# A Householder tridiagonalisation rebuilt around the product of A with the unscaled column

## The edit

A step multiplies A by the unscaled column x, as soon as A is updated, in place of by u. Products with u follow by a correction, since u differs from x in one entry. VectorE makes u as a column, and the factor h becomes a product of two reciprocals, alpha and eta, with no half_x and no denominator to add up. ScalarE takes the sign and the root, copies the row, the column and a second row scaled by eta, and in each step takes two parts of the input statistics, first all totals and then all squares, with one operation for all means between. TensorE's products have 128 columns in each step, with no shrinking, and one matmul of 256 columns at the end of a step replaces five of 128. The diagonal is computed at the end, from alpha, eta and the products, by four small operations of VectorE, in place of by a matmul with ones.

```diff
 def householder(k):          # TensorE
-    nc.tensor.matmul(banks[7][:, 0:2], x_wide, ident[:, t:N + 1:N - t], start=True, stop=True).then_inc(s_ready, 1)
+    nc.tensor.matmul(banks[7][:, 0:2], x_wide, base[:, t:N + k + 1:N - 1], start=True, stop=True).then_inc(s_ready, 1)
     if t + 1 < N:
-        nc.tensor.matmul(banks[0][:, t + 1:N], x_wide, ident[:, t + 1:N], ...).then_inc(xb_ready, 1)
-    keep_clock(1, B[5])
-    pe.wait_ge(u_ready, k + 1)
+        nc.tensor.matmul(banks[0][:, 0:N], x_wide, ident[:, 0:N], ...).then_inc(xb_ready, 1)
+        if k:
+            pe.wait_ge(taken, taken_by(k - 1, ETA_ROW))
+        nc.tensor.matmul(banks[3][:, 0:N], x_wide, minus_ident[:], ...).then_inc(xb_ready, 1)
     pe.wait_ge(a_ready, k + 1)
-    nc.tensor.matmul(banks[1][:, live(k)], u_c.to_broadcast([N, N]), A[:, live(k)], ...).then_inc(pb_ready, 1)
-    nc.tensor.matmul(banks[2][:, 0:1], A[:], u_c, start=True, stop=True).then_inc(p_ready, 1)
-    keep_clock(4, B[5])
+    nc.tensor.matmul(banks[2][:, 0:N], x_wide, A[:], start=True, stop=True).then_inc(yrow_ready, 1)
+    if t + 1 < N:
+        nc.tensor.matmul(banks[4][:, 0:1], A[:], x_c, start=True, stop=True).then_inc(ycol_ready, 1)
+        pe.wait_ge(u_ready, k + 1)
+        nc.tensor.matmul(banks[1][:, 0:N], S_(UC).to_broadcast([N, N]), A[:], ...).then_inc(p_ready, 1)
+    idle(IDLE_BEHIND)
...
 # ScalarE, in each step
-    two_sigma(k) <- Sqrt, half_x(k) <- Abs, S_(ST) <- Copy
+    nc.scalar.activation(minus_sign(k), banks[7][:, 0:1], ACT.Sign).then_inc(sigma_ready, 1)
+    nc.scalar.activation(sigma(k), banks[7][:, 1:2], ACT.Sqrt).then_inc(sigma_ready, 1)
+    ...
+    statistic(2 * k)
+    ...
+        nc.scalar.activation(eta_row[:, t + 1:N], banks[3][:, t + 1:N], ACT.Copy,
+                             scale=eta[:, t:t + 1]).then_inc(taken, 1)
+    statistic(2 * k + 1)
...
+def reflector(k):            # VectorE, new
+    dve.wait_ge(sigma_ready, 2 * k + 2)
+    n_s = step(V.tensor_tensor(minus_s, minus_sign(k), sigma(k), ALU.mult))
+    n_ut = step(V.scalar_tensor_tensor(out=minus_ut, in0=minus_sign(k), scalar=sigma(k), in1=x_t, ...))
+    dve.wait_ge(hv, n_s)
+    V.scalar_tensor_tensor(out=S(UC), in0=ident[:, t:t + 1], scalar=minus_s, in1=column(k), ...).then_inc(u_ready, 1)
+    n_al = step(V.reciprocal(alpha[:, t:t + 1], minus_s))
+    dve.wait_ge(hv, n_ut)
+    n_eta = step(V.reciprocal(eta[:, t:t + 1], minus_ut))
+    dve.wait_ge(hv, n_al)
+    n_xa = step(V.tensor_tensor(S(XA), S(XM), alpha[:, t:t + 1], ALU.mult))
+    n_am = step(V.tensor_tensor(S(AM), below[:, t:t + 1], alpha[:, t:t + 1], ALU.mult))
+    dve.wait_ge(hv, n_xa)
+    n_hx = step(V.tensor_tensor(S(HX), S(XA), eta[:, t:t + 1], ALU.mult))
+    dve.wait_ge(taken, taken_by(k, ROW))
+    dve.wait_ge(yrow_ready, k + 2)
+    n_uy = step(V.tensor_tensor_reduce(out=wB[:, t:N], in0=banks[2][:, t:N], in1=u_row(k)[:, t:N], ..., accum_out=uyB[:, t:t + 1]))
+    dve.wait_ge(hv, n_hx)
+    step(V.tensor_tensor(S(HXA), S(HX), alpha[:, t:t + 1], ALU.mult))
+    dve.wait_ge(ycol_ready, k + 1)
+    n_ya = step(V.scalar_tensor_tensor(out=S(YA), in0=banks[4][:, 0:1], scalar=S(AM), in1=nudge[:, t + 1:t + 2], ...))
+    return n_uy, n_ya
+
+def update(k, n_uy, n_ya):   # VectorE, new; below_of(t) is one 128x1 operation
+    dve.wait_ge(hv, n_ya)
+    V.scalar_tensor_tensor(out=column(t), in0=S(HXA), scalar=uyB[:, t:t + 1], in1=S(YA), ...).then_inc(x_ready, 1)
+    dve.wait_ge(p_ready, k + 1)
+    n_z = step(V.scalar_tensor_tensor(out=S(Z_), in0=alpha[:, t:t + 1], scalar=uyB[:, t:t + 1], in1=banks[1][:, t:t + 1], ...))
+    dve.wait_ge(taken, taken_by(k, COLUMN))
+    n_w = step(V.tensor_tensor(S(W_), S(YA), S(ACOL), ALU.add))
+    step(V.scalar_tensor_tensor(out=A[:, live(k)], in0=banks[1][:, live(k)], scalar=S(HX), in1=A[:, live(k)], ...))
+    dve.wait_ge(hv, n_w)
+    n_v = step(V.scalar_tensor_tensor(out=S(V_), in0=S(HX), scalar=S(Z_), in1=S(W_), ...))
+    below_of(t)
+    dve.wait_ge(taken, taken_by(k, ETA_ROW))
+    dve.wait_ge(hv, n_v)
+    V.scalar_tensor_tensor(out=A[:, live(k)], in0=eta_row[:, live(k)], scalar=S(V_), in1=A[:, live(k)], ...).then_inc(a_ready, 1)
```

More of the change, by code:

```diff
@@ L22 @@
 REFINES = 3
+NUDGE = 1e-10
+IDLE_BEHIND = 256
 HELD = 4
@@ L67, in build @@
         adj = sb("adj", [N, N])
-        ident = sb("ident", [N, N + 1])
+        base = sb("base", [N, 2 * N])
+        ident, Um = base[:, 0:N], base[:, N:2 * N]
         ones = sb("ones", [N, N])
@@ L75, in build @@
         A = sb("A", [N, N])
-        uB = sb("uB", [N, 2, N])
-        UC = sb("UC", [N, N, 3])
-        Um = UC[:, :, 2]
+        rowsB = sb("rowsB", [N, 3 * N])
+        invB = sb("invB", [N, N, 2])
+        uyB = sb("uyB", [N, N])
+        nudge = sb("nudge", [N, N])
+        minus_below = sb("minus_below", [N, N])
         wB = sb("wB", [N, N])
@@ L187, in build, with sigma, minus_sign, u_row @@
         STEPS = N - 1
[L188 to L195, removed]
+        XM, XA, HX, YA, HXA, W_, Z_, V_, ACOL, UC, AM = range(10, 21)
+        def sigma(k):
             return sc[:, 26 + k % 2:27 + k % 2]
-        def half_x(k):
+        def minus_sign(k):
             return sc[:, 28 + k % 2:29 + k % 2]
+        def u_row(k):
+            at = (1 + k % 2) * N
+            return rowsB[:, at:at + N]
+        eta_row, minus_ident = m[0], UT
+        ROW, COLUMN, ETA_ROW = range(1, 4)
+        def taken_by(k, what):
+            return 1 + 3 * k + what
+        ETA, HV_STEP = 5, 15
+        def at_hv(k, what):
+            return HV_STEP * k + what
+        def column(k):
+            return base[:, N + k:N + k + 1]
+        alpha = invB[:, :, 0]
+        eta = invB[:, :, 1]
         def live(k):
-            return slice(k + 1, N)
+            return slice(k + 2, N)
         def S_(i):
@@ L277, in build @@
         out_dram = out.rearrange("b n d -> n b d")
-        STAT_LAG = 2
-        def stat_at(k):
-            return max(0, k - STAT_LAG) + sum(k > 10 * (e + 1) for e in range(BATCH - STEPS + STAT_LAG))
         @block.sync
@@ L476, in _, with x_total, x_means, x_square @@
             nc.scalar.activation(sc[:, 6:7], sc[:, 4:5], ACT.Sqrt).then_inc(rs_out, 1)
-            def x_statistics(b):
-                total, lower, at = ln[:, 0, b:b + 1], ln[:, 3, b:b + 1], X[:, b, :]
+            def x_total(b):
                 if b % (BATCH // X_CHUNKS) == 0:
                     act.wait_ge(x_in[b // (BATCH // X_CHUNKS)], 16)
[L483 to L487, removed]
-                                     accum_out=ln[:, 1, b:b + 1]).then_inc(stats_done, 1)
+                if b > 1:
+                    act.wait_ge(stats_done, b - 1)
+                nc.scalar.activation(QP[b % 2], X[:, b, :], ACT.Copy, accum_out=ln[:, 0, b:b + 1]).then_inc(stats_done, 1)
+            def x_means():
+                act.wait_ge(stats_done, BATCH)
+                nc.scalar.activation(ln[:, 3, :], ln[:, 0, :], ACT.Copy, scale=-1.0 / D).then_inc(stats_done, 1)
+                act.wait_ge(stats_done, BATCH + 1)
+            def x_square(b):
+                act.wait_ge(stats_done, BATCH + b)
+                nc.scalar.activation(QP[b % 2], X[:, b, :], ACT.Square, bias=ln[:, 3, b:b + 1],
+                                     accum_out=ln[:, 1, b:b + 1]).then_inc(stats_done, 1)
+            def statistic(n):
+                if n < BATCH:
+                    x_total(n)
+                else:
+                    if n == BATCH:
+                        x_means()
+                    x_square(n - BATCH)
+            act.wait_ge(yrow_ready, 1)
+            nc.scalar.activation(dB[:, 0:1], banks[6][:, 0:1], ACT.Copy).then_inc(taken, 1)
             for k in range(STEPS):
@@ L492, in _ @@
                 act.wait_ge(s_ready, k + 1)
[L493 to L497, removed]
-                if t + 1 < N:
[L499 to L505, removed]
+                nc.scalar.activation(minus_sign(k), banks[7][:, 0:1], ACT.Sign).then_inc(sigma_ready, 1)
+                nc.scalar.activation(sigma(k), banks[7][:, 1:2], ACT.Sqrt).then_inc(sigma_ready, 1)
+                if t + 1 < N:
+                    act.wait_ge(xb_ready, 2 * k + 1)
+                    nc.scalar.activation(u_row(k)[:, t + 1:N], banks[0][:, t + 1:N], ACT.Copy).then_inc(taken, 1)
+                    act.wait_ge(a_ready, k + 1)
+                    nc.scalar.activation(S_(ACOL), A[:, t:t + 1], ACT.Copy, scale=below[:, t:t + 1]).then_inc(taken, 1)
+                statistic(2 * k)
+                if t + 1 < N:
+                    act.wait_ge(xb_ready, 2 * k + 2)
+                    act.wait_ge(hv, at_hv(k, ETA))
+                    nc.scalar.activation(eta_row[:, t + 1:N], banks[3][:, t + 1:N], ACT.Copy,
+                                         scale=eta[:, t:t + 1]).then_inc(taken, 1)
+                statistic(2 * k + 1)
+            for n in range(2 * STEPS, 2 * BATCH):
+                statistic(n)
             act.wait_ge(ln_var, 1)
@@ L674, in keep_clock, with idle @@
```

(158 more changed lines are left out.)

37 lines of the change are left out of this document (16 added, 21 removed).

## What the kernel has to compute

```python
def _L0_gnn_ref(features, A, W1, b1, W2, b2):
    deg = jnp.sum(A, axis=0) + jnp.sum(A, axis=1) - jnp.diagonal(A)
    d_inv_sqrt = jnp.where(deg > 0, jax.lax.rsqrt(deg), 0.0)
    L_norm = d_inv_sqrt[:, None] * (jnp.diag(deg) - A) * d_inv_sqrt[None, :]
    _, U = jnp.linalg.eigh(L_norm)
    agg = jnp.einsum('mn,bnd->bmd', U.T, features)
    h = jax.nn.relu(agg @ W1 + b1)
    return jnp.einsum('nm,bmd->bnd', U, h @ W2 + b2)

h = jnp.maximum(_layernorm(x, axis=-1), 0.0)
x = x + _L0_gnn_ref(h, adj, ...)
h = jnp.maximum(_layernorm(x, axis=-1), 0.0)
x = x + _L1_gnn_ref(h, adj, ...)      # graph convolutions and LSTM windows
```

## Where the time went without the edit

| what | us |
|---|---|
| time, median of 3 runs | 1360.0 (1359.89 to 1366.04) |
| the profiled execution: time, span | 1349.57, 1347.7 |
| first root of the tridiagonalisation (ScalarE) | at 8.85 |
| stretch 61 to 343.3 (tridiagonalisation): VectorE busy, TensorE busy, ScalarE busy | 279.09, 271.32, 204.87 of 282.30 |
| stretch 346 to 475 (eigenvalues, eigenvectors): VectorE busy | 126.02 of 129 |
| stretch 475 to the end (mostly the layers): TensorE busy | 851.36 of 873 |

### Its profile

How to read it: one execution, slowest core, us unless ns; L and a number is a source line. 1 busy time by engine, 2 the same in 40 slices (tenths; PEclk the granted TensorE clock), 3 DMA queues, 4 the chain that set the end, 5 groups by cost and what they waited for, 6 DMA issues and landing times.

```text
span 1347.7 us, 28362 instructions
## 1 busy us (share of the span) xinstructions
PE 1255.6 (93%) x8489; PEld 1124.5 (83%) x8489; DVE 991.2 (74%) x4880; ACT 917.3 (68%) x3438; POOL 331.7 (25%) x1205
## 2 busy tenths in 40 slices
PE   8889999999776379999999999999999999999997
PEld 7778888888665368788989989989989889899897
DVE  9999999999999977766774565655645655645645
ACT  4677777777599302267957858768579588578575
POOL 0288888888886010000110000000000000000000
PEclk9999999999789679999999999999999999999999
DMA  9500000000000003300010000100100100100001
GB/s 265 128 2 2 1 2 2 2 2 2 1 1 1 0 1 95 94 1 1 1 31 0 16 16 0 31 0 0 31 0 0 31 0 0 31 0 16 17 1 33
DMA packets 43642, 28.99 MB, mean 22 GB/s; under 512 B 1520, under 2 KB 39440, under 8 KB 43536
## 3 DMA queue, kind: packets, MB, share of 16 engines
q1 hardware_dynamic: 43536, 27.81, 7.6%
HBM read 19.42 MB, written 8.39 MB: 21 GB/s over the span
## 4 chain that ended last, share of the span: by engine, by line
PE 70%; DVE 20%; ACT 3%; issue 2%; ACTq 0%; DVEq 0%
PE bank L894 14%; PE bank L884 11%; PE bank L889 9%; PE bank L897 8%; PE bank L674 7%; PE bank L814 2%; PE bank L866 2%; PE bank L687 2%; PE bank L858 2%; PE bank L822 2%; PE bank L681 2%; PE bank L852 2%; PE bank L829 2%; PE bank L837 2%; ACT BIG L615 1%
## 5 line engine op out<-in xcount | busy, mean ns | idle before, releaser
L615 ACT ACTIVATE BIG<-bank,bias 128x128 f32<-128x128 f32 (+2 forms) x544 | 226.8, 417 | 161.6 <-PE bank L897 102.1
L894 PE MATMUL bank<-spare,wT 128*128 128x256 f32 (+2 forms) x1408 | 311.3, 321 | 0.0
L615 ACT ACTIVATE PV<-bank,bias 128x256 f32<-128x256 f32 (+2 forms) x704 | 301.6, 431 | 0.0
L894 PEld LDWEIGHTS bank<-spare,wT 128*128 128x128 f32 x1408 | 234.8, 191 | 13.2
L884 PE MATMUL bank<-spare,wT 128*128 128x128 f32 (+2 forms) x1088 | 226.3, 319 | 4.1 <-DVE spare L1610 2.7
L1596 DVE TENSOR_TENSOR BIG<-BIG,PV 128x128 f32<-128x128 f32 (+2 forms) x192 | 63.0, 328 | 207.5 <-ACT BIG L615 207.4
L674 PE MATMUL bank<-ones 128*128 128x128 f32 x1350 | 213.6, 291 | 1.1 <-POOL ones L313 1.1
L884 PEld LDWEIGHTS bank<-spare,wT 128*128 128x128 f32 x1088 | 169.5, 191 | 19.2 <-DVE spare L1610 6.1
L674 PEld LDWEIGHTS bank<-ones 128*128 128x128 f32 x1350 | 174.7, 195 | 1.1 <-POOL ones L313 1.1
L897 PE MATMUL bank<-spare,wT 128*128 128x128 f32 (+2 forms) x768 | 169.7, 303 | 0.0
L889 PE MATMUL bank<-spare,wT 128*128 128x128 f32 (+2 forms) x768 | 141.7, 307 | 3.7 <-DVE spare L1608 1.2
(11 more groups left out here) (478 smaller groups left out, 2670.5 us busy)
## 6 DMA issues: line engine op xcount, KB each, us to landing
spare<-in_x SPq DMA_DIRECT2D x32, 256.0 KB, 3.9
out<-X SPq DMA_DIRECT2D x32, 256.0 KB, 2.4
spare<-in_L_gnn_Wih SPq DMA_DIRECT2D x4, 256.0 KB, 4.5
spare<-in_L_gnn_Whh SPq DMA_DIRECT2D x4, 256.0 KB, 4.4
W<-in_L_gnn_W SPq DMA_DIRECT2D x2, 64.0 KB, 3.1
Wg<-in_L_gnn_Wg SPq DMA_DIRECT2D x2, 64.0 KB, 2.6
adj<-in_adj SPq DMA_DIRECT2D x1, 64.0 KB, 1.8
X<-in_x SPq DMA_DIRECT2D x4, 0.5 KB, 17.6
```

The source lines that it names most:

```text
L615: last = nc.scalar.activation(gate_out[q][i][:, 0:T], gate(i, q, T), ACT.Tanh if q == GATE_G else ACT.Sigmoid, bias=bias[:, at:at + 1])
L894: last = nc.tensor.matmul(gate(i, q, T), wT[:, 0, p - 1, q * D:(q + 1) * D], xt, start=True, stop=(j == 0))
```

## Forecast, written ahead of the run

VectorE was taken to bound the 127 tridiagonalisation steps: 0.30 us less each, 38 us, plus two us at the leaf, with the diagonal costing as much; written as 1360 - 40 = 1320 us, between 1296 and 1338.

## Timing with the edit

The edit saved 2.7% of the run time.

The changed kernel takes 1323.12 us (median of 4 runs, 1322.99 to 1323.46) against 1359.95 us before (median of 4 runs, 1351.77 to 1366.04): a ratio of 0.9733, 95% interval 0.9682 to 0.9785. The profiled executions differ by less than the medians, 1347.7 against 1321.1 us of span, 26.6 us: the profiled execution of the kernel before was among its shortest ones. Both parts of the gain need a cause, the 26.6 us and the 10 us more of the medians.

A forecast was written before the change was run, and what follows sets the result against it.

The forecast's parts named there:

- VectorE bounds the stage: Tridiagonalisation, 127 steps: VectorE sets the time, busy 279.09 of the 282.30 us read.
- the start of a step stays at about 1.05 us: Step of the tridiagonalisation: from the column to the end of A's update about 1.05 us stay.
- the gain arrives at the end: After the tridiagonalisation: what follows starts earlier by the whole gain; the leaf's sign is done 62 us before its use.
- About 1.2 us from the root to the next column: Second part of a step: about 1.2 us in place of 1.54, a step 0.30 less, 38 us in 127.
- The product with the column is there before VectorE needs it: TensorE's product with A starts about 0.3 us after A's last update; its result comes before VectorE reaches the reduction.
- TensorE's clock stays at its upper level: Tridiagonalisation: TensorE has about 1.9 us of work in a step, below VectorE; the clock was expected to stay up.
- Two us from the matmul that the leaf no longer waits for: At the leaf: a matmul no longer waited for gains two us more.
- as much lost at the end to the diagonal: End of the stage: the diagonal's operations cost as much as the two us gained at the leaf.
- The statistics: ScalarE's work in a step: about 2.0 us in all, staying below VectorE; no separate gain named for the statistics.
- A table load in each step: ScalarE's Sign and Sqrt share no table: two 1.28 us loads a step, 325 us, so 1685 us; slower had chance 0.08.

## Review

### Why the prediction came out as it did

The main cause is a shorter chain of VectorE. In the tridiagonalisation a step runs from one column to the next, and the stretch from VectorE's first instruction behind the root to the next column fell from 1.61 to 1.35 us in the first 20 steps and from 1.53 to 1.28 in late ones. The mean step fell from 2.630 to 2.407 us, 28 us in all, and the spans of the two profiled executions differ by 26.6. Two chained copies put into this stretch of the changed kernel, with the instruction behind them made to wait as well, cost 53.5 us (1376.65 us): the chain sets the step.

The point by point:

- **VectorE bounds the stage, the start of a step stays at about 1.05 us, and the gain arrives at the end.** This held in the main: the start is 1.04 us in a step read mid-way, and the sign that GpSimd computes on the side (the leaf) is used 26.8 us earlier, with 38 us to spare. But over all steps except the leaf's the start grew in the mean from 1.02 to 1.06 us, and in late ones from 0.92 to 0.99, which took some 5 us of the gain back.
- **About 1.2 us from the root to the next column, so 0.30 us a step and 38 us in all.** This is the term that was mis-sized. It measured 1.29 us mid-way and 1.35 early, 0.22 us a step and 28 us. The 1.2 doesn't follow from the old mean spacing of 0.13 us: the new stretch has eleven intervals from its first instruction to the next column, which would be 1.43 us at that spacing. I had taken more off because fewer instructions wait for the one just ahead, and took off too much. In the changed kernel, neighbours that need nothing of each other start 0.07 us apart (0.13 behind a SCALAR_TENSOR_TENSOR), and a link that waits for the one just ahead takes about 0.19 us, or 0.24 before the next column. Such links still make up a good part of the new stretch. In the kernel before, one instruction fewer gained only 0.03 to 0.07 us a step, as it had filled a wait.
- **The product with the column is there before VectorE needs it.** This held, with little to spare. With the product made to wait for u, as before the change, and nothing else undone, the kernel took 1364.06 us: VectorE idled 37.5 us for the product in 123 steps. So the shorter chain pays only together with the product of the unscaled column: behind u the product is the next limit. What the earlier product would be worth with the old chain wasn't measured.
- **TensorE's clock stays at its upper level.** In the changed kernel this held but for a short while: its granted clock was 0.57 in the 4 us from 55 to 59, behind the pause of the leaf, where one step took 3.36 us, and 1.00 from 59 to 316 us. What the prediction lacked is that the clock doesn't always stay there in the kernel before. In an execution of 1366.0 us it fell to 0.50 at 312 us, and the last 11 steps took about 3.8 us each in place of 2.4. By their times and mean clocks 14 of 32 runs were of this kind, at 1358.7 to 1374.0 us; the rest lie at 1349.6 to 1355.2. With only the two products of the kernel before widened to 128 columns, all ten runs took 1349.07 to 1351.7 us; with one VectorE instruction less in place of that, all ten took 1342.68 to 1344.42, with no such fall either. The change does both, it widens the products and shortens the step; it also replaces the filler matmuls, and its four runs agree within 0.5 us. By their times three of the four runs behind the median of before are of the kind with the fall, and this is where the 10 us come from by which the medians differ more than the traces; what of the change keeps the clock up stays open. Width by itself doesn't: with the product waiting for u the broadcast products kept their 128 columns, and the profiled execution still was at the lower level from 59 to 86 us.
- **Two us from the matmul that the leaf no longer waits for, as much lost at the end to the diagonal.** The leaf's step measured 1.44 us less (5.45 to 4.01), 1.2 beyond the ordinary gain of a step, and the four operations of the diagonal run from 315.14 to 316.44, 1.3 us. The two do cancel, at a smaller size. But then the terms add up to 38 us and to 1322; the 40 that were subtracted are a slip of 2 us.
- **The statistics** were expected to matter only as far as ScalarE stays below VectorE. With the old statistics back in the changed kernel it took 1325.88 us, 2.8 more, most of it in three steps in which ScalarE takes two matrices.
- **A table load in each step**, the way to a slower kernel, didn't come: ScalarE's sign and root take 0.17 us each and start 0.06 us apart, and no table load is recorded in the steps.

So the forecast of 1320 us lay this near the measured 1323.12 by luck, through two errors of opposite sign: the chain gave 28 us where 38 were expected, and the steadier clock gave about 10 that were not expected at all.

### What to carry to other kernels

In a chain of tiny VectorE instructions, count the links that wait for the instruction just ahead, not the instructions: one that fills such a wait is nearly free, and taking it away gains nearly nothing. Here one taken away from the old chain gained about 0.05 us a step, and two copies put as links into the new one, with a wait behind them, cost 0.42. Shortening one engine's chain pays only as far as the other engine's result comes early enough, so start that product from an operand that is ready sooner and correct it afterwards. And when a kernel's runs spread, set their times beside the mean granted clock of each execution before explaining a difference of medians from a single trace.

### What was not expected of the hardware

A dependent link of VectorE between 128x1 operations took 0.18 to 0.20 us from start to start, an independent neighbour 0.07 us (0.13 behind a SCALAR_TENSOR_TENSOR). The Trainium skill, in VectorE: DVE Perf Modes, section The DRAIN you can't avoid, says that a semaphore after each of eight copies cost nothing extra. It also says there that a next operation that is not held starts earlier. The traces agree with the second, by the 0.07 us; for these small operations they differ from the first, as a link with a wait takes about 0.19 us, and the measurement decides.

TensorE was recorded as busy for 87.35 of 88 us ahead of the fall of its clock in the kernel before, and for 85.08 of the same 88 us in the changed kernel, whose clock didn't fall there. So in this stretch the busy share of the profile didn't tell the two apart. The two broadcast products had 12 to 16 columns in the last steps ahead of the fall, and products of 128 columns alone were enough to be rid of it in ten runs, but so were steps 0.05 us shorter with the products left narrow. Early in the stage it was otherwise: behind the pause of the leaf the clock of the changed kernel fell after 4 us in which TensorE was busy for 2.42, with broadcast products of 128 columns. The Trainium skill, in TensorE: Matmul & The Clock Gate, Part 1, says that the clock is gated by how busy TensorE has been lately and has two states, half and full. The traces agree on the two levels, 0.50 and 1.00. Why the fall comes in some executions of the same program and not in others stays open.
